# Bias and base weights written into the PSUM banks ahead of the matmuls, in an adaLN and int8 feed-forward kernel

### What does this kernel compute?

```python
out = einsum('btc,oc->bto', x, W_base) + b_base
h = einsum('btc,erc->bter', x, As)
y = out + einsum('bter,eor,be->bto', h, Bs, w) * 2.0
lhs_scale = maximum(max(abs(y), axis=2), 1e-12) / 127      # one per row
rhs_scale = maximum(max(abs(rhs), axis=0), 1e-12) / 127    # one per column
acc = int_dot(round(y / lhs_scale), round(rhs / rhs_scale))
result = x + acc * lhs_scale * rhs_scale
```

### What was edited?

The bias row is loaded as one row and spread to all partitions by a matmul with ones. VectorE copies the base weight chunk into a fold bank before the fold (seed_w), ScalarE copies the bias into a y bank before the product (seed_y), and the matmuls accumulate onto them with start=False. Chunks 2 and 3 of the first sample keep the add. The adds of line 523 (but for those two) and of line 533 are gone. In the first batch the order on ScalarE and VectorE is another, and the matmul that spreads the column scale comes a tile earlier. The lines that declare semaphores are left out here.

```diff
--- before.py
+++ after.py
@@ -170,7 +173,6 @@
                 sp.dma_start(w_base[:, 2 * h:2 * h + 2], w_rows[:, 2 * h:2 * h + 2]).then_inc(w_in[h], 16)
                 if h == 0:
                     load_first_tiles(0)
-            sp.dma_start(bias_all[:], bias.unsqueeze(0).to_broadcast([P, O])).then_inc(bias_in, 16)
             load_first_tiles(1)
             f_rows = ffn_w.rearrange("p (n k) -> p n k", n=NB)
             for h in range(2):
@@ -233,32 +235,40 @@
         def _(pe):
             def fold(f, s, k):
 
-                wait(pe, w_lo_set, f - 3 if isinstance(f, int) and f < KC + 2 else f - 1)
+                wait(pe, w_seed_set, f - 2)
                 ps = w_ps[k % 2]
-                nc.tensor.matmul(ps[:], a_chunk(a_hi, s, k), b_hi[:], start=True, stop=False)
-                nc.tensor.matmul(ps[:], a_chunk(a_hi, s, k), b_lo[:], start=False, stop=False)
-                nc.tensor.matmul(ps[:], a_chunk(a_lo, s, k), b_hi[:], start=False, stop=True).then_inc(folded, 1)
+                nc.tensor.matmul(ps[:], a_chunk(a_hi, s, k), b_hi[:], start=False, stop=False,
+                                 skip_group_check=True)
+                nc.tensor.matmul(ps[:], a_chunk(a_hi, s, k), b_lo[:], start=False, stop=False,
+                                 skip_group_check=True)
+                nc.tensor.matmul(ps[:], a_chunk(a_lo, s, k), b_hi[:], start=False, stop=True,
+                                 skip_group_check=True).then_inc(folded, 1)
 
             def first_fold_hi(k):
-
-                nc.tensor.matmul(first_w_ps[k][:], a_chunk(a_hi, 0, k), b_hi[:], start=(k != 0), stop=False)
+                seeded = k == 1
+                nc.tensor.matmul(first_w_ps[k][:], a_chunk(a_hi, 0, k), b_hi[:], start=(k > 1), stop=False,
+                                 skip_group_check=seeded)
                 pe.wait_ge(b_lo_set, 1)
-                nc.tensor.matmul(first_w_ps[k][:], a_chunk(a_hi, 0, k), b_lo[:], start=False, stop=False)
+                nc.tensor.matmul(first_w_ps[k][:], a_chunk(a_hi, 0, k), b_lo[:], start=False, stop=False,
+                                 skip_group_check=seeded)
 
             def first_fold_lo(k):
-
+                seeded = k == 1
                 pe.wait_ge(a_lo_set, 1)
-                nc.tensor.matmul(first_w_ps[k][:], a_chunk(a_lo, 0, k), b_hi[:], start=False, stop=True
-                                 ).then_inc(folded, 1)
+                nc.tensor.matmul(first_w_ps[k][:], a_chunk(a_lo, 0, k), b_hi[:], start=False, stop=True,
+                                 skip_group_check=seeded).then_inc(folded, 1)
 
             def product_chunk(ps, s, t, k):
                 hi, lo = xt_hi[:, s, t, k], xt_lo[:, s, t, k]
-                nc.tensor.matmul(ps[:], hi, w_hi[:, s, k], start=(k == 0), stop=False)
-                nc.tensor.matmul(ps[:], hi, w_lo[:, s, k], start=False, stop=False)
-                return nc.tensor.matmul(ps[:], lo, w_hi[:, s, k], start=False, stop=(k == KC - 1))
+                nc.tensor.matmul(ps[:], hi, w_hi[:, s, k], start=False, stop=False, skip_group_check=True)
+                nc.tensor.matmul(ps[:], hi, w_lo[:, s, k], start=False, stop=False, skip_group_check=True)
+                return nc.tensor.matmul(ps[:], lo, w_hi[:, s, k], start=False, stop=(k == KC - 1),
+                                        skip_group_check=True)
 
             def first_product_chunk(t, k):
 
+                if t == 0 and k == 0:
+                    pe.wait_ge(bias_all_set, 1)
                 pe.wait_ge(xt_hi_set, t + 1)
                 pe.wait_ge(xt_lo_set, t + 1)
                 pe.wait_ge(w_hi_set, k + 1)
@@ -269,9 +279,7 @@
 
             def product(j, b, s, t):
 
-                wait(pe, q_set, j - NT + 1)
-                if isinstance(j, int) and j == NT:
-                    pe.wait_ge(f_scale_set, 1)
+                wait(pe, y_seed_set, j - 1)
                 wait(pe, xt_hi_set, j + 1)
                 wait(pe, xt_lo_set, j + 1)
                 for k in range(KC):
@@ -311,8 +319,10 @@
                         to = z_ps[k // 2][:].bitcast(bf16)[:, (k % 2) * N + n * P:(k % 2) * N + (n + 1) * P]
                         tr = nc.tensor.transpose(to, halves(f_round[:, n])[:, k * P:(k + 1) * P], ident_bf[:])
                 tr.then_inc(f_transposed, 1)
+
+            def ffn_scales_spread():
+
                 pe.wait_ge(f_diag_set, 1)
-
                 pe.wait_ge(q_set, 1)
                 nc.tensor.matmul(y_ps[0][:], ones[:], f_diag[:].rearrange("p n c -> p (n c)"),
                                  start=True, stop=True).then_inc(f_spread, 1)
@@ -320,14 +330,20 @@
 
 
             pe.wait_ge(warm_set, 1)
-            for _ in range(8):
-                nc.tensor.matmul(z_ps[0][:], warm[:, 0:P], warm[:], start=True, stop=True)
+            for ps in (*z_ps, *w_ps, *y_ps[2:]):
+                mm = nc.tensor.matmul(ps[:], warm[:, 0:P], warm[:], start=True, stop=True)
+            mm.then_inc(warmed, 1)
+            pe.wait_ge(ones_set, 1)
+            pe.wait_ge(bias_in, 16)
+            for ps in y_ps[0:2]:
+                nc.tensor.matmul(ps[:], ones[0:1, :], bias_row[:], start=True, stop=True).then_inc(bias_spread, 1)
             pe.wait_ge(ident_set, 1)
             pe.wait_ge(w_in[0], 16)
             nc.tensor.matmul(first_w_ps[0][:], ident[:], w_base[:, 0], start=True, stop=False)
             pe.wait_ge(a_hi_set, 1)
             pe.wait_ge(b_hi_set, 1)
             first_fold_hi(0)
+            pe.wait_ge(w_seed_set, 1)
             first_fold_hi(1)
             for k in range(2):
                 first_fold_lo(k)
@@ -351,6 +367,8 @@
                         n = NT * s + t
                         if first and n == NT:
                             ffn_weights()
+                        if first and n == NT - 1:
+                            ffn_scales_spread()
                         if first and 2 <= n <= NT:
                             product(j, b, s, t)
                         if folds and t == 0:
@@ -397,10 +415,10 @@
 
             def weights_hi(f, s, k):
 
-                if isinstance(f, int) and f == 0:
-                    act.wait_ge(folded, 1)
+                if isinstance(f, int) and 2 <= f < KC:
+                    act.wait_ge(w_eff_set, f - 1)
                 else:
-                    wait(act, w_eff_set, f)
+                    wait(act, folded, f + 1)
                 if k == 0:
                     wait(act, y_mm, f - NT)
                 nc.scalar.copy(w_hi[:, s, k], w_bank(f, k)[:]).then_inc(w_hi_set, 1)
@@ -420,6 +438,13 @@
                 wait(act, y_inv_set, j + 1)
                 nc.scalar.activation(q[:, t % 2], y_ps[t][:], ACT.Copy, bias=MAGIC + Q_OFF,
                                      scale=y_inv[:, n:n + 1]).then_inc(q_set, 1)
+
+            def seed_y(j, t):
+
+                wait(act, q_set, j - NT + 1)
+                if isinstance(j, int) and j == NT:
+                    act.wait_ge(f_scale_set, 1)
+                nc.scalar.copy(y_ps[t][:], bias_all[:]).then_inc(y_seed_set, 1)
 
             def integers(j, t):
 
@@ -446,12 +471,21 @@
                 act.wait_ge(f_transposed, 1)
                 nc.scalar.activation(f_q[:, 0:2].rearrange("p k n -> p (k n)"), z_ps[0][:].bitcast(i16),
                                      ACT.Copy, bias=-Q_OFF).then_inc(f_q_set, 1)
+
+            def take_ffn_scales():
                 act.wait_ge(f_spread, 1)
                 nc.scalar.copy(f_scale[:], y_ps[0][:]).then_inc(f_scale_set, 1)
 
+            act.dma_start(bias_row[:], bias.unsqueeze(0)).then_inc(bias_in, 16)
             act.wait_ge(lora_in, 16)
             nc.scalar.copy(b_hi[:], b_raw).then_inc(b_hi_set, 1)
             gated_a_hi(0, 0)
+            act.wait_ge(bias_spread, 1)
+            nc.scalar.copy(bias_all[:], y_ps[0][:]).then_inc(bias_all_set, 1)
+            act.wait_ge(warmed, 1)
+            act.wait_ge(bias_all_set, 1)
+            for t in range(2, NT):
+                seed_y(t, t)
             first_tokens_hi(0)
             weights_hi(0, 0, 0)
             weights_hi(1, 0, 1)
@@ -473,13 +507,17 @@
                 quantize_ffn_weights(1)
                 quantize(1, 1)
                 weights_hi(NT + 2, 1, 2)
+                take_ffn_scales()
                 integers(1, 1)
+                seed_y(NT, 0)
+                seed_y(NT + 1, 1)
                 gated_a_hi(2, 0)
                 tokens_hi(0, 1, 1)
                 weights_hi(NT + 3, 1, 3)
+                quantize(2, 2)
+                seed_y(NT + 2, 2)
                 take_ffn_weights()
                 tokens_hi(0, 1, 2)
-                quantize(2, 2)
                 integers(2, 2)
                 tokens_hi(0, 1, 3)
 
@@ -495,6 +533,8 @@
                         quantize(j - 1, (n - 1) % PT)
                         if not (last and s == 1):
                             weights_hi(j + NT, 1 - s, t)
+                        if not (last and n > NT):
+                            seed_y(j + 3, (t - 1) % NT)
```

(58 more changed lines are left out.)

### What does the profiler show before the change?

One profiled execution on the slowest core, in us unless ns is written; L12 is line 12 of the kernel. 1 busy time (PEld: TensorE's weight loads), 2 busy tenths in 40 slices (PEclk: granted clock), 3 DMA queues, 4 the chain that ended last, 5 costly groups with the idle time before them and its releaser, 6 DMA issues.

```text
span 293.0 us, 4581 instructions
## 1 busy us (share of the span) xinstructions
PE 282.8 (97%) x1256; PEld 206.1 (70%) x1256; DVE 246.0 (84%) x477; ACT 161.1 (55%) x280; POOL 181.1 (62%) x149
## 2 busy tenths in 40 slices
PE   5998999999999999999999999999999999999992
PEld 2685777777777777777777777777777777777761
DVE  3698799888898887989889888888889989888675
ACT  3658665645655564665556466455546645644331
POOL 1644457586666658566666856656685765666453
PEclk9999999999999999999999999999999999999998
DMA  7993253865849587595948867494865949445594
GB/s 209 418 424 97 45 171 107 281 206 187 228 152 290 157 279 205 180 240 153 312 127 258 220 197 239 123 318 150 267 194 195 254 119 320 154 115 188 138 290 185
DMA packets 44393, 61.47 MB, mean 210 GB/s; under 512 B 34912, under 2 KB 35168, under 8 KB 40416
## 3 DMA queue, kind: packets, MB, share of 16 engines
q1 hardware_dynamic: 44384, 61.36, 68.0%
HBM read 36.45 MB, written 16.78 MB: 182 GB/s over the span
## 4 chain that ended last, share of the span: by engine, by line
PE 94%; DMA 2%; DVE 1%; issue 1%; ACT 0%; SPq 0%; DVEq 0%
PE y_ps L256 20%; PE y_ps L257 20%; PE y_ps L258 20%; PE z_ps L301 18%; PE w_ps L238 5%; PE w_ps L239 5%; PE w_ps L240 5%; DMA w_base<-w_base_t_dram 2%; PE w_ps L376 1%; PE w_ps L327 0%; DVE z_last L633 0%; PE y_ps L317 0%; PE z_ps L312 0%; DVE w_lo L527 0%; DVE w_ps L523 0%
## 5 line engine op out<-in xcount | busy, mean ns | idle before, releaser
L662 POOL TENSOR_TENSOR xt_lo<-xt,xt_hi 128x512 fp32r<-128x512 f32 x64 | 82.7, 1293 | 94.6 <-ACT xt_hi L416 86.7
L256 PE MATMUL y_ps<-w_hi,xt_hi 128*128 128x512 f32 x256 | 100.5, 393 | 1.8 <-issue 1.4
L421 ACT ACTIVATE q<-y_ps,y_inv 128x512 f32<-128x512 f32 x64 | 44.1, 690 | 105.0 <-DVE y_inv L541 105.0
L257 PE MATMUL y_ps<-w_lo,xt_hi 128*128 128x512 f32 x256 | 99.7, 390 | 0.0
L258 PE MATMUL y_ps<-w_hi,xt_lo 128*128 128x512 f32 x256 | 99.6, 389 | 0.0
L671 POOL TENSOR_TENSOR out_sb<-z,x_res 128x512 f32<-128x512 f32 x62 | 80.2, 1295 | 8.4 <-DVE z L548 8.4
L533 DVE TENSOR_TENSOR y_ps<-y_ps,bias_all 128x512 f32<-128x512 f32 x64 | 44.5, 695 | 19.0 <-PE y_ps L258 19.0
L301 PE MATMUL z_ps<-f_q,q_t 128*128 128x512 bf16 x244 | 58.0, 380 | 0.0
L256 PEld LDWEIGHTS y_ps<-w_hi,xt_hi 128*128 128x128 f32 x256 | 48.1, 188 | 14.0 <-issue 3.4
L257 PEld LDWEIGHTS y_ps<-w_lo,xt_hi 128*128 128x128 f32 x256 | 48.2, 188 | 10.2
L258 PEld LDWEIGHTS y_ps<-w_hi,xt_lo 128*128 128x128 f32 x256 | 48.1, 188 | 10.2
(11 more groups left out here) (64 smaller groups left out, 138.8 us busy)
## 6 DMA issues: line engine op xcount, KB each, us to landing
x_res<-x_in_dram SPq DMA_DIRECT2D x16, 1024.0 KB, 6.6
xt<-x_t_dram SPq DMA_DIRECT2D x15, 1024.0 KB, 5.2
out_dram<-out_sb SPq DMA_DIRECT2D x30, 512.0 KB, 3.2
w_base<-w_base_t_dram SPq DMA_DIRECT2D x2, 512.0 KB, 6.4
xt<-x_t_dram SPq DMA_DIRECT2D x2, 512.0 KB, 7.7
f_raw<-ffn_w_dram SPq DMA_DIRECT2D x2, 512.0 KB, 9.7
q_t<-q_int SPq DMA_TRANSPOSE x62, 2.6
out_dram<-out_sb SPq DMA_DIRECT2D x3, 256.0 KB, 2.0
```

The lines of the kernel that those rows point to most:

```text
L256: nc.tensor.matmul(ps[:], hi, w_hi[:, s, k], start=(k == 0), stop=False)
L257: nc.tensor.matmul(ps[:], hi, w_lo[:, s, k], start=False, stop=False)
L421: nc.scalar.activation(q[:, t % 2], y_ps[t][:], ACT.Copy, bias=MAGIC + Q_OFF, scale=y_inv[:, n:n + 1]).then_inc(q_set, 1)
L662: nc.gpsimd.tensor_tensor(xt_lo[:, s, t], xt[:, s, t], xt_hi[:, s, t].bitcast(fp32), ALU.subtract).then_inc(xt_lo_set, 1)
```

### What were the times without the change?

| | |
|---|---|
| median of 3 runs | 295.06 us (294.87 to 295.9) |
| the profiled execution's own time | 294.75 us |
| its span | 293.0 us |
| granted TensorE clock, mean of the span | 0.997 |
| TensorE busy | 282.8 us (97%) |
| VectorE busy | 246.0 us (84%) |
| GpSimd busy | 181.1 us (62%) |
| ScalarE busy | 161.1 us (55%) |
| TensorE's share of the chain of waits | 94% |
| VectorE base weight adds, line 523 | 61 of 698 ns |
| VectorE bias adds, line 533 | 64 of 695 ns |
| VectorE row maxima, line 535 | 64 of 692 ns |
| ScalarE quantizations, line 421 | 64 of 690 ns |

### What was predicted before the run?

The prediction took TensorE to bound the kernel, with nothing from the loop and almost nothing at the end. The first batch's late int8 product, closed gap and late seed included, gave 295.1 + 2.2 = 297.3 us, range 294.7 to 298.8.

### Faster or slower?

New time over old: 1.0118, so slower.

The changed kernel takes 299.16 us (median, 299.08 to 299.51) against 295.06 us, a ratio of 1.0118 with a 95% interval of 1.0091 to 1.0144: slower by 4.1 us. The profiled execution took 299.29 us with a span of 297.6 us, 4.6 us more than the span before. The five times behind the 295.06 us are four of 294.8 to 295.1 and one of 295.9.

A forecast was written before the change was run, and what follows sets the result against it.

The forecast's parts named there:

- The loop gives nothing: Loop, 60 to 100 us: TensorE is always busy, moved adds and copies lie off the path, so no change.
- The end gives almost nothing: End of kernel: the last bias add goes, but TensorE's own products, 1.73 us from 284.75, carry the chain; almost nothing back.
- The gap of 1.45 us before the fifth product closes: First batch: TensorE's wait until 28.37 for f_scale goes because the scale product comes earlier; minus 1.45 us.
- The late seed of chunk 6 costs 0.9 us: First batch: chunk 6's fold waits for a seed issued behind w_lo of chunk 5, ending near 21.7, not 20.8; plus 0.9.
- f_q comes behind the third quantization: First batch: ScalarE takes f_q later, ready about 34.2 us; int8 product 2.3 us later than 31.89, gap and seed included.
- The last part of the chain: First batch, after w_hi of chunk 7: w_lo, seed, VectorE's f_q, row maximum with scale, quantization, y seed, f_q; together 5.4 us.
- the 28.8: First batch: time in us near which w_hi of chunk 7 was to end, followed through both engines' order.
- The predicted 2.2 us: Whole kernel: loss kept from the late int8 product, since TensorE has no idle time afterwards; 295.1 + 2.2 = 297.3 us.

### Why was the prediction right in direction and too small?

The prediction said 297.3 us, 2.2 more than before, with a range up to 298.8. Measured were 299.16 us, 4.1 more and above that range.

**Main cause: with the bias spread by one-row matmuls, TensorE starts at its slow pace, 0.43 us a matmul instead of 0.23.** The change puts two float32 matmuls on a single row between the warm matmuls (matmuls on constants that run before any data has arrived) and the first fold. TensorE was occupied with them from 4.20 to about 7.9 us and yet stayed at the slow pace: folds ran 0.43 us apart until 13.1 us instead of 0.23 us apart from the first, and the first product began at 14.10 us instead of 10.67, 3.43 us late. In the kernel before, two unread one-row matmuls in that place gave 298.17 us, the same two on 128 rows 295.03 us, on one chip. The spread with its own load and copy, alone in the kernel before, gave 298.12 us against 296.07 us.

Every trace starts at the slow pace: in all eight the warm matmuls begin 0.40 to 0.43 us apart, and the last folds ahead of the first product 0.23 us apart. Why a single row keeps the slow pace up is not shown; the clock column reads 1.00 from 0 to 13 us in all eight.

Two limits. In the changed kernel itself the spread was never taken out cleanly: with the bias by one wide DMA of 256 KB instead, the kernel took 299.28 us, because the base weight then came at 7.98 us and the folds began at the slow pace as well. And the cost is not paid each time: the spread alone in the kernel before took 295.0 us in two of ten executions, and the changed kernel with f_q taken earlier took 294.7 us in one of ten.

**The step that failed** is one not taken: the sum began in the first batch and left the start at zero. The prediction costed the new matmuls nowhere, though the diff puts two of them, four passes, ahead of the first fold. In place of that zero the traces show 3.43 us.

**The loop gives nothing.** Right: TensorE is busy 40.00 of 40.00 us from 60 to 100 us in both traces, though VectorE fell from 246.0 to 206.2 us. The seeds of the base weight saved VectorE nearly nothing apiece, 680 ns a copy against 698 an add (means in the traces); what it lost is the bias adds, 64 of 695 ns. Moving work off an engine that is not the bottleneck bought no time.

**The end gives almost nothing.** Right: TensorE's own products of 1.73 us stand there in both chains.

**The gap of 1.45 us before the fifth product closes.** Right: that product begins 2.56 us later than before, where the first began 3.43 us later.

**The late seed of chunk 6 costs 0.9 us.** It cost 0.35: the seed ended at 24.9 us, 3.2 us after the predicted 21.7, but TensorE came to the fold at 24.6 us, 3.8 us later than before.

**f_q comes behind the third quantization and makes the int8 product 2.3 us late, gap and seed included.** The mechanism was right, TensorE waited 1.84 us for it; the size was off. Less the 3.43 us of the start, the int8 product was 4.57 - 3.43 = 1.1 us late. The last part of the chain, from the end of chunk 7's high part to f_q, was predicted as 5.4 us and took 36.41 - 31.21 = 5.2. The rest of the miss lies ahead of it: the high part was predicted to end at 28.8 us and ended at 31.2, which less the 3.43 us of the start is 27.8. How the 28.8 was summed the prediction does not say. A likely reason, not shown, is that full durations were added, while ScalarE starts an instruction before the one ahead of it ends: two seeds of 0.60 us took 1.12. With f_q taken before the third quantization the wait went, and the end came only 1.1 us earlier for it, as a fold then waited 0.70 us for its seed.

The sum of the traces: 3.43 + 1.14 = 4.57 us, against 4.60 at the last matmuls and 4.1 between the medians. The predicted 2.2 us lacked the first term and had the second twice too large. With the second term right the prediction would have been about 296.2 us, farther off; that it came as near as it did is in part luck.

### What carries over to other kernels?

Cost every instruction that a change puts on TensorE ahead of the first real product, and ask how many rows it uses: one-row matmuls were not cheap ahead of the first folds (298.17 us against 295.03 with 128 rows). What they cost later, at the fast pace, no run measured. Full-width work that went on from the warm matmuls until the first operands had landed held the times within 0.6 us (294.82 to 295.39), where the kernel before, with a 1.6 us pause there in its trace, spread over 1.9 on the same chip. In a chain of many short ScalarE instructions take the distance between starts from a row, not the sum of durations (here 1.12 us for two of 0.60). Relieving VectorE of 40 us of work off the path gave nothing in the loop, and reordering the fill of the pipeline for it cost 1.14 us at the first int8 product.

### What did the runs show of the hardware?

- One-row float32 matmuls at the start, TensorE being occupied without a recorded pause from 1.53 us on, left it at the slow pace: the pace doubled only at about 10.8, 12.1 and 13.1 us in three traces with the bias spread, and at 13.0 with the unread one-row matmuls, always behind full-width matmuls that had begun at 7.9. With 128 rows in the same place it doubled before 7.3. Where the pace doubles varies among these traces: up to 10.2 us the first three traces differ by at most 0.01 us, and they part only behind that.
- The same eight full-width warm matmuls, starting at the same times, were followed by the fast pace in one trace and not in another. In the kernel before the last of them is recorded with 0.42 us and the others with 0.61 to 0.63, and the base weight's two passes and the first matmul of the fold, after a pause of 1.61 us, took 1.17 us; in the changed kernel with the bias by one wide DMA all eight are recorded with 0.61 to 0.63, and after a pause of 2.85 us the same three took 2.27 us, and the pace doubled only at about 10.8 us. Ends of matmuls are modelled in these traces, so the 0.42 is a weaker sign than a distance between starts. So the two groups of times of the kernel before are probably starts with the fast pace early and late; that is not shown, as only one of its executions was traced.
- The profile's granted clock reads 1.00 in these stretches at either pace (0 to 13 us in all eight traces). The distance between the starts of matmuls is what shows it.
- With a DMA of 256 KB issued ahead of it, TensorE could take the base weight 1.46 us later (7.98 instead of 6.52).
